# The end of the gate in a graph layer: last product on VectorE, a three-part split, and the residual added through TensorE

**Trace summary.** How to read it: one execution, slowest core, us unless ns; L and a number is a source line. 1 busy time by engine, 2 the same in 40 slices (tenths; PEclk the granted TensorE clock), 3 DMA queues, 4 the chain that set the end, 5 groups by cost and what they waited for, 6 DMA issues and landing times.

```text
span 1334.0 us, 24333 instructions
## 1 busy us (share of the span) xinstructions
PE 1286.0 (96%) x10108; PEld 1119.7 (84%) x10108; DVE 978.7 (73%) x1771; ACT 786.3 (59%) x1298; POOL 215.8 (16%) x108
## 2 busy tenths in 40 slices
PE   9999999999999989999999999999999999999998
PEld 8999644699844479889988999889999999988986
DVE  8775677775677788688878668967677777779555
ACT  3455888645698756566747455645455554447344
POOL 0210587300297600002021001010000000000100
PEclk9999999999999999999999999999999999999899
DMA  9275356145354324152464452444455555233200
GB/s 362 74 251 188 128 180 163 38 141 176 134 188 121 95 96 161 45 210 64 186 238 143 177 183 91 165 157 155 165 178 186 195 190 178 72 129 144 84 1 25
DMA packets 31120, 195.35 MB, mean 146 GB/s; under 512 B 4241, under 2 KB 4369, under 8 KB 15010
## 3 DMA queue, kind: packets, MB, share of 16 engines
q1 hardware_dynamic: 31010, 193.79, 42.9%
HBM read 183.55 MB, written 3.93 MB: 141 GB/s over the span
## 4 chain that ended last, share of the span: by engine, by line
PE 80%; DVE 9%; ACT 6%; POOL 3%; issue 1%; DMA 1%; POOLq 0%; SPq 0%; DVEq 0%; ACTq 0%
PE PS L370 63%; PE PS L1177 6%; PE PS L1186 4%; PE PS L375 3%; PE PS L777 2%; POOL WK L1388 2%; DVE WL L313 1%; POOL WL L320 1%; ACT WH L306 1%; DVE SM L634 1%; ACT PS L1255 1%; PE PS L1534 1%; DMA RT<-AS 1%; PE PS L1522 0%; ACT WK L2100 0%
## 5 line engine op out<-in xcount | busy, mean ns | idle before, releaser
L313 DVE TENSOR_TENSOR WL<-w,WH 128x768 fp32r<-128x768 f32 x366 | 352.6, 974 | 156.6 <-ACT WH L306 154.6
L306 ACT ACTIVATE WH<-w 128x768 fp32r<-128x768 f32 x381 | 315.6, 841 | 242.4 <-PE PS L370 236.3
L370 PE MATMUL PS<-XS,WH 128*128 128x256 f32 x2256 | 407.3, 283 | 2.4 <-DVE XS L584 1.4
L370 PEld LDWEIGHTS PS<-XS,WH 128*128 128x128 f32 x2256 | 347.0, 188 | 7.2 <-issue 2.8
L370 PE MATMUL PS<-XS,WL 128*128 128x256 f32 x1128 | 317.4, 281 | 0.0
L370 PEld LDWEIGHTS PS<-XS,WL 128*128 128x128 f32 x1128 | 212.4, 188 | 0.0
L1313 DVE TENSOR_TENSOR WK<-PS,WK 128x1024 f32<-128x1024 f32 x128 | 151.6, 1220 | 51.5 <-ACT PS L1255 51.5
L1388 POOL TENSOR_TENSOR WK<-WK 128x1024 f32<-128x1024 f32 x64 | 152.9, 2392 | 195.4 <-ACT WK L1252 195.4
L370 PE MATMUL PS<-WH,GS 128*128 128x256 f32 x864 | 160.8, 284 | 4.8 <-issue 1.4
L1255 ACT ACTIVATE PS<-PS 128x1024 f32<-128x1024 f32 x128 | 127.3, 1012 | 25.5 <-PE PS L1177 20.5
L370 PEld LDWEIGHTS PS<-WH,GS 128*128 128x128 f32 x864 | 135.7, 190 | 7.6 <-issue 4.0
(11 more groups left out here) (295 smaller groups left out, 2073.6 us busy)
## 6 DMA issues: line engine op xcount, KB each, us to landing
w<-f2W_in SPq DMA_DIRECT2D x40, 1152.0 KB, 5.5
w<-Wrel_in SPq DMA_DIRECT2D x12, 1152.0 KB, 7.0
WK<-qrep_in SPq DMA_DIRECT2D x16, 768.0 KB, 6.1
w<-f1Wi_in SPq DMA_DIRECT2D x8, 1152.0 KB, 6.4
w<-f1Wo_in SPq DMA_DIRECT2D x8, 1152.0 KB, 5.2
w<-f3Wqkv_in SPq DMA_DIRECT2D x6, 1152.0 KB, 14.8
RT<-qg_rows SPq DMA_DIRECT2D x16, 384.0 KB, 6.5
RT<-AS SPq DMA_DIRECT2D x32, 192.0 KB, 6.8
```

Source lines behind the costliest of these rows:

```text
L306: A.e.activation(w_hi(i), w_raw(i), ACT.Copy).then_inc(*hi("w", i))
L313: V.e.tensor_tensor(w_lo(i), w_raw(i), w_hi(i), ALU.subtract).then_inc(*lo("w", i))
L370: ins = T.e.matmul(o, l, r, start=i == 0 and first, stop=i == n - 1 and last, skip_group_check=lint)
```

**Timings so far.**

| | before |
|---|---|
| median of 3 runs | 1336.73 us (1336.16 to 1338.02) |
| the profiled execution's own time | 1335.77 us |
| its span | 1334.0 us |
| PE busy | 1286.0 us (96%) |
| DVE busy | 978.7 us (73%) |
| ACT busy | 786.3 us (59%) |
| POOL busy | 215.8 us (16%) |
| chain that ended last | PE 80%, DVE 9%, ACT 6%, POOL 3% |

**Computes.**

```python
def _gate(h, q, Wg, bg, Wq, bq):              # h 256x768, q 8x64x768
    h3 = h.reshape(B, N, F)                   # B=8, N=32, F=768
    hg = jnp.einsum('bnf,gf->bng', h3, Wg[:, :F])
    qg = jnp.einsum('blf,gf->blg', q, Wg[:, F:]) + bg
    attn = jax.nn.sigmoid(hg[:, :, None, :] + qg[:, None, :, :])
    qi = jnp.einsum('bnlf,blf->bnf', attn, q)
    alpha = jax.nn.sigmoid(jnp.einsum('bnf,gf->bng', h3, Wq[:, :F])
                           + jnp.einsum('bnf,gf->bng', qi, Wq[:, F:]) + bq)
    hn = alpha * jnp.tanh(qi) + (1.0 - alpha) * h3
    return hn.reshape(B * N, F)
...
h = jax.nn.relu(_rgcn(x, W_rel1, W_root1, b1, src, dst, edge_type))
h = _gate(h, query_embs, Wg, bg, Wq, bq)
h = jax.nn.relu(_rgcn(h, W_rel2, W_root2, b2, src, dst, edge_type))
h = _gate(h, query_embs, Wg, bg, Wq, bq)
...
x = x + _L0_gnn_ref(_layernorm(x, axis=-1), ...)
x = x + _L0_ffn_ref(_layernorm(x, axis=-1)[None], ...)[0]
```

**Modification.**

- For the last of the 32 pairs VectorE multiplies part 1 too, out of PSUM (`weigh_both`); GpSimd does 31 pairs.
- Parts 1 and 2 of a pair change double banks on odd pairs (`place`), and TensorE selects in the order 0, 2, 1.
- `qiT` is split in three pieces, columns 0 to 192, 192 to 224 and 224 to 256; GpSimd subtracts the first. The last batch's sums are copied ahead of the second piece's subtraction.
- Behind the second gate, chunks 1 and 2 of x are put into PSUM by TensorE with an identity (`nodes_x`), the new state is added there by matmuls with the identity in place of transposes, and ScalarE copies the result to x (`nodes_copy`). Chunk 0 is still added by VectorE. VectorE takes all statistics after the last state.
- One `bridge` of the gate is left out, and `warm` ahead of the layer norm has 4 products and not 5. In the feed-forward block the third weight tile's preparation comes after the affine step.

```diff
@@ -25,4 +25,4 @@
 NEDGE_T = 32
-WARM = (5, 8, 8, 8, 8, 6, 5)
-BRIDGE = {"gate": (2, 2, 3), "f0c": (4, 5, 5), "g3": (4,), "f3": (2, 5), "one": (9, 14)}
+WARM = (4, 8, 8, 8, 8, 6, 5)
+BRIDGE = {"gate": (2, 3), "f0c": (4, 5, 5), "g3": (4,), "f3": (2, 5), "one": (9, 14)}
 GADD = 6
@@ -931,2 +931,6 @@
         SP = [PS[:, 1024 * (1 + i):1024 * (2 + i)] for i in range(3)]
+
+        def place(p, q):
+            return 3 - q if q and p % 2 else q
+
         GR = [RT[:, 1536 * i:1536 * (i + 1)] for i in range(2)]
@@ -935,3 +939,3 @@
         QA = wk(7680, n=384)
-        QI = ((0, 224), (224, 256))
+        QI = ((0, 192), (192, 224), (224, 256))
         zsum = col("zsum")
@@ -1105,3 +1109,3 @@
         def prod(n, p, q):
-            return pool if q == 1 else vec, "prod" + n, p, q
+            return pool if q == 1 and p < NPR - 1 else vec, "prod" + n, p, q
 
@@ -1174,4 +1178,4 @@
                     j = 2 * (p % 4) + u
-                    o = bank_at(2 + 2 * q + i, ("sg" + n, p, q, i),
-                                (act, "sig" + n, p, q) if q == 1 else (vec, "prod" + n, p, q))
+                    o = bank_at(2 + 2 * place(p, q) + i, ("sg" + n, p, q, i),
+                                (act, "sig" + n, p, q) if q == 1 and p < NPR - 1 else (vec, "prod" + n, p, q))
                     ins = T.e.matmul(o, PK[:, j * P:(j + 1) * P], GR[b % 2][:, c:c + 512], start=True, stop=True)
@@ -1214,3 +1218,3 @@
             for p in range(2, NPR):
-                for q in range(3):
+                for q in (0, 2, 1):
                     select(p, q)
@@ -1223,6 +1227,10 @@
                 sums(p, 1)
-                bridge("gate" + n, p - NPR + 2, 0)
+            if n == "1":
+                bridge("gate" + n, 0, 0)
+            else:
+                nodes_x(1)
             turn_q(7)
-            bridge("gate" + n, 2, 0)
-            T.wait_ge(vec, "lower", "qi" + n, 1)
+            bridge("gate" + n, 1, 2)
+            T.wait_ge(pool, "lower", "qi" + n, 0)
+            T.wait_ge(vec, "lower", "qi" + n, 2)
             for f in range(6):
@@ -1238,2 +1246,4 @@
             nodes(n, 1)
+            if n == "2":
+                nodes_x(2)
 
@@ -1249,8 +1259,8 @@
                 A.wait_ge(pe, "sel" + n, p, q)
-                if q == 1:
+                if q == 1 and p < NPR - 1:
                     free_sg(A, n, p)
-                    A.e.activation(SG[p % NSG][:, :, 1024:1536], SP[q].rearrange("p (u n) -> p u n", u=2),
+                    A.e.activation(SG[p % NSG][:, :, 1024:1536], SP[place(p, q)].rearrange("p (u n) -> p u n", u=2),
                                    ACT.Sigmoid).then_inc(*act("sig" + n, p, q))
                 else:
-                    A.e.activation(SP[q], SP[q], ACT.Sigmoid).then_inc(*act("sig" + n, p, q))
+                    A.e.activation(SP[place(p, q)], SP[place(p, q)], ACT.Sigmoid).then_inc(*act("sig" + n, p, q))
 
@@ -1269,3 +1279,3 @@
             for i, (n0, n1) in enumerate(QI):
-                A.wait_ge(vec, "qi" + n, (6, 7)[i])
+                A.wait_ge(vec, "qi" + n, 5 + i)
                 act_upper(ASv[:, 0, :, n0:n1], qiT[:, :, n0:n1], "qi" + n, i)
@@ -1283,2 +1293,4 @@
                 nodes_act(1)
+            else:
+                nodes_copy(1)
 
@@ -1312,5 +1324,11 @@
                 free_sg(V, n, p)
-                V.e.tensor_tensor(SG[p % NSG][:, q // 2, 0:1024], SP[q], GQ[p // 4 % 2][:, 0:1024],
+                V.e.tensor_tensor(SG[p % NSG][:, q // 2, 0:1024], SP[place(p, q)], GQ[p // 4 % 2][:, 0:1024],
                                   ALU.mult).then_inc(*vec("prod" + n, p, q))
 
+            def weigh_both(p):
+                V.wait_ge(act, "sig" + n, p, 1)
+                V.e.tensor_tensor(SG[p % NSG][:, :, 1024:1536], SP[place(p, 1)].rearrange("p (u n) -> p u n", u=2),
+                                  GQ[p // 4 % 2][:, 1024:1536].unsqueeze(1).broadcast_to((P, 2, 512)),
+                                  ALU.mult).then_inc(*vec("prod" + n, p, 1))
+
             feed_vec(gh + 6)
@@ -1328,2 +1346,4 @@
                 weigh(p, 0)
+                if p == NPR - 1:
+                    weigh_both(p)
                 if p < 2:
@@ -1337,5 +1357,5 @@
                     sum_out(p // 4 - 1)
-            for i, (n0, n1) in enumerate(QI):
-                if i:
-                    sum_out(7)
+            sum_out(7)
+            for i, (n0, n1) in tuple(enumerate(QI))[1:]:
+                if i == 2:
                     q_in(7)
@@ -1354,5 +1374,7 @@
             for f in range(6):
+                if f == 5 and n == "2":
+                    renew(4)
                 V.wait_ge(pe, "w", qq_ + f)
                 V.e.tensor_tensor(aT[:, f, :], aT[:, f, :], ps("al" + n, f)[:, 0:256], ALU.add).then_inc(*vec("pre" + n, f))
-                if f:
+                if f and (f < 5 or n == "1"):
                     renew(f - 1)
@@ -1363,7 +1385,4 @@
                     x_lower("2", 0)
-                if f == 4 and n == "2":
-                    nodes_vec(0)
-                    nodes_stat(0)
                 if f == 5 and n == "2":
-                    nodes_vec(1)
+                    nodes_vec(0)
             if n == "1":
@@ -1383,3 +1402,3 @@
             qq_ = FIRST["qq" + n]
-            for p in range(NPR):
+            for p in range(NPR - 1):
                 s = SG[p % NSG][:, :, 1024:1536]
@@ -1391,2 +1410,6 @@
                     feed_pool(qq_ + p - 3)
+            n0, n1 = QI[0]
+            G.wait_ge(act, "upper", "qi" + n, 0)
+            G.e.tensor_tensor(ASv[:, 1, :, n0:n1], qiT[:, :, n0:n1], ASv[:, 0, :, n0:n1],
+                              ALU.subtract).then_inc(*pool("lower", "qi" + n, 0))
 
@@ -1394,9 +1417,29 @@
 
-            b = bank_at(c, ("nd" + n, c), (vec, "lower", "hN2", c) if n == "1" else (vec, "xadd", c))
             T.wait_ge(vec, "hnew" + n, 2 * c + 1)
+            if n == "1" or c == 0:
+                i = c if n == "1" else 1
+                b = bank_at(i, ("nd" + n, c), (vec, "lower", "hN2", c) if n == "1" else (vec, "xadd", c))
+            else:
+                b = ps("nd" + n, c)
             for m in range(2):
                 for k in range(2):
-                    ins = tr(b[:, m * 256 + k * P:m * 256 + (k + 1) * P], hT[:, 2 * c + k, m * P:(m + 1) * P])
+                    o, h = b[:, m * 256 + k * P:m * 256 + (k + 1) * P], hT[:, 2 * c + k, m * P:(m + 1) * P]
+                    if n == "1" or c == 0:
+                        ins = tr(o, h)
+                    else:
+                        ins = mm(o, [(h, ident)], False, m == 1 and k == 1, True)
             ins.then_inc(*pe("nd" + n, c))
 
+        def nodes_x(c):
+
+            b = bank_at((1, 0, 2)[c], ("nd2", c), (act, "xadd", c))
+            T.wait_ge(x_in, "x")
+            for m in range(2):
+                ins = mm(b[:, m * 256:(m + 1) * 256], [(ident, x3[:, m, c * 256:(c + 1) * 256])], m == 0, False, True)
+            ins.then_inc(*pe("ndx", c))
+
+        def nodes_copy(c):
+            A.wait_ge(pe, "nd2", c)
+            act_copy(x3[:, :, c * 256:(c + 1) * 256], ps("nd2", c).rearrange("p (m f) -> p m f", m=2), "xadd", c)
+
         def nodes_act(c):
@@ -1443,5 +1486,6 @@
             gate_vec("2")
-            nodes_stat(1)
-            nodes_vec(2)
-            nodes_stat(2)
+            for c in range(3):
+                if c:
+                    V.wait_ge(act, "xadd", c)
+                nodes_stat(c)
 
@@ -1772,4 +1816,4 @@
         def l0ffn_act():
-            A.wait_ge(vec, "xadd", 2)
             fetch("f0a", ACT.Sqrt)
+            nodes_copy(2)
             A.wait_ge(vec, "f0a", "moments", 1)
@@ -1781,4 +1825,4 @@
             fetch("f0bthen", ACT.Sigmoid)
-            feed_act(fq + NPAIR - 1)
             affine_act("nT0", "f0g1", "f0b1")
+            feed_act(fq + NPAIR - 1)
             A.wait_ge(pe, "z0")
@@ -1861,5 +1905,5 @@
             V.e.reciprocal(once, once).then_inc(*vec())
+            affine_vec("nT0", "f0g1", "f0b1")
             feed_vec(fq + NPAIR - 1)
             V.wait_ge(vec)
-            affine_vec("nT0", "f0g1", "f0b1")
             for m in range(2):
```

More of the change, by code:

```diff
@@ L1363, in gate_vec @@
                     x_lower("2", 0)
-                if f == 4 and n == "2":
+                if f == 5 and n == "2":
                     nodes_vec(0)
-                    nodes_stat(0)
-                if f == 5 and n == "2":
-                    nodes_vec(1)
             if n == "1":
@@ L1781, in l0ffn_act @@
             fetch("f0bthen", ACT.Sigmoid)
+            affine_act("nT0", "f0g1", "f0b1")
             feed_act(fq + NPAIR - 1)
-            affine_act("nT0", "f0g1", "f0b1")
             A.wait_ge(pe, "z0")
```

**Predicted.** The prediction took TensorE's waits for other engines at both gate ends as the limit. Gains of 1.5 + 1.2 + 1.4 = 4.1 us gave 1332.6 us, between 1329.5 and 1335.5.

**Effect.** About level: a run takes 0.49% less time than it did.

| | before | after |
|---|---|---|
| median | 1337.72 us (1336.16 to 1338.91, 5 runs) | 1330.39 us (1329.05 to 1332.45, 5 runs) |
| ratio after to before | | 0.9951, 95% interval 0.9939 to 0.9962 |
| profiled execution's own time | 1335.77 us | 1329.05 us |
| span | 1334.0 us | 1327.3 us |
| PE busy | 1286.0 us | 1280.3 us |

A forecast was written before the change was run, and what follows sets the result against it.

The forecast's parts named there:

- The gate ends: Ends of both gates: VectorE's faster last product and the copy starting at once gain 1.5 us in the first, 1.2 in the second.
- The tail from the copy on: Gate end, from the copy of the last sums to the first alpha product: stays at 2.6 us.
- The two matmuls that carry x: Second gate's end: they stand ahead of the last transposes and keep back about 0.3 us, leaving 1.2 us gained.
- The pairs: Pairs in the gates: TensorE idles only 1.5 us ahead of its selects; a pair keeps 3.2 us, the rotation gives nothing.
- Behind the second gate: From the second gate to the affine step: last state about 1.4 us sooner, 1.25 us gained, plus 0.15 us from the weight tile.
- the statistics bunched behind it: Behind the second gate's last state: bunched statistics count against the 1.4 us, two under matmuls and ScalarE's copy; 1.25 us remain.
- the weight tile's place: Feed-forward block: preparing the weight tile behind the affine step gains 0.15 us more.
- The slower outcome: Pairs: new select order delays ScalarE's sigmoids 0.1 us in each of 60, costing 6 us, about 1338 us; slower: chance 0.05.

**Why the prediction was right in its range and wrong in the pairs.**

The prediction said 1332.6 us from a gain of 4.1 us: 1.5 us at the first gate's end, 1.2 us at the second's, 1.4 us behind it, and nothing in the pairs. Measured were 1330.39 us, in its range of 1329.5 to 1335.5, and 6.6 us by the ratio. By the trace the three places took 3.9 of the 4.1 us; the pairs, put at nothing, took another 2.0 us, which is most of what the sum lacks.

The main cause, and the largest part of the gain, is the end of the two gates: the large subtraction left VectorE's queue, the copy of the last sums moved ahead of what was left of it, and VectorE took the last product. From the seventh batch's copy to the first alpha product it was 13.45 and 13.44 us before and is 12.18 us in both gates after, 2.5 us in all. It took both moves. With the old split, the large subtraction on VectorE and the copy behind it put back, the stretch took 14.61 and 14.25 us, TensorE's clock at the alpha products fell from 1.00 to 0.84 and 0.75, and the kernel took 1337.56 us, a ratio to before of 1.0008 (0.9997 to 1.0018): nothing of the gain was left, and the gate ends were longer than before the change. With the last product put back on GpSimd alone the stretch took 12.75 and 12.88 us and the kernel 0.9952 of before.

Point by point:

- **The gate ends, 2.7 us predicted, 2.5 us measured: right in size and mechanism, with the two moves counted together.** The prediction had VectorE's product bring the last sums sooner and the copy freed from the subtraction, and put the copy 9.3 us after the seventh one in the second gate; it came after 9.31 us, and 10.86 us before. Alone, the moves are not worth their shares. The product is worth 0.57 and 0.70 us, given the new split. The split is worth 2.43 and 2.07 us, given the new product. Against the kernel before, the new split and copy with the product still on GpSimd gave 0.70 and 0.56 us (with the pairs' new order, which costs at this place), and the new product with the old split lost 1.16 and 0.81 us, since a product on VectorE also delays the reduction and all that followed it in the old order.
- **The tail from the copy on, said to stay at 2.6 us: wrong by 0.3 us.** It took 2.88 us in both gates. A subtraction of 192 elements on VectorE took 1.08 us there and 0.36 us where GpSimd was idle; the reduction stood behind it.
- **The two matmuls that carry x, 0.3 us: too much.** The first gate has no such matmuls, and both gates' tails are the same within 0.01 us. The last transposes of the second gate do begin 0.2 us later behind the copy, but the reduction waits for the long subtraction anyway.
- **The pairs, said to keep their 3.2 us (measured 3.26 before): this step failed.** Four pairs went from 13.05 to 12.90 us, and from the first select to the seventh copy the gates gained 1.14 and 0.83 us. The prediction read TensorE's idle time before the selects, 1.5 us in 62, as all there was to gain. That sum hardly changed, to 1.4 us; what changed is ScalarE, whose wait for the part selected third stood inside a merged row of two sigmoids. These took 1.94 to 2.14 us and now take 1.93. Order and rotation only work together. With the order alone four pairs took 13.83 us and the kernel 1.0034 of before (1.0020 to 1.0048). The net is less than the pairs show: with order and rotation both undone the end of a gate was 0.5 to 0.6 us shorter, and the kernel took 0.9953 of before, not to be told from 0.9951.
- **Behind the second gate, 1.25 us to the moments and 0.15 us behind them: right in sum, 1.04 and 0.37 us measured.** The fifth state now comes ahead of the sixth sum, and two additions are off VectorE. Counted from the first alpha product the last state was ready 1.52 us sooner, where 1.4 was said, but from it to the moments it took 2.95 us and not 2.47: the statistics bunched behind it cost 0.48 us, not the 0.15 us that the prediction's terms leave for them. TensorE's wait for the last state fell from 3.35 to 0.50 us, and its clock in the stretch behind is 1.00 where it was 0.67 in 484 to 488 us. The 0.37 us are the weight tile's place: with the tile ahead again, the stretch took 5.11 us and not 4.74, at a clock of 1.00. The prediction gave its 0.15 us without a working. With the tile ahead, ScalarE's and VectorE's affine steps end 4.9 and 5.0 us after the moments; without it VectorE's ends after 3.96 us and ScalarE's, the later, after 4.69.
- **The slower outcome, if the new order delayed the sigmoids by 0.1 us a pair: did not come.** Without the rotation the loss does come: four pairs take 13.83 us against 13.05 before the change, 0.2 us a pair.

The table explains 6.1 of the 6.7 us of span up to the product behind the affine step, 0.2 us of them ahead of the first gate, in code that is the same. The other 0.6 us lie in the unchanged rest of 842 us and are not explained; the same rest took 840.8 to 843.1 us in the six kernels with a part undone. Undoing the pairs' order and rotation, the product's move or the way x is added each cost less than the times can resolve, whose intervals are 0.13 to 0.19% to either side, so their shares rest on one trace each.

**What to carry to other kernels.**

On an in-order engine, look at what stands ahead of the instruction that ends the stage. A large subtraction whose result is needed only later stood ahead of a copy of 0.56 us on which everything waited. While it stood there, speeding up the last product made the gate's end longer (by 1.16 and 0.81 us); once it was out of the way, the faster product gave 0.57 and 0.70 us. When parts are reordered over a fixed set of banks, work out for each what it then waits for: the order that feeds the consumer can make the producer wait for a slower reader, unless the banks rotate along.

**What the runs showed of the hardware.**

In the gate ends of the six kernels that have the new split, twelve places in all, a VectorE subtraction with both inputs in SBUF did not end before a GpSimd subtraction in SBUF that had begun earlier. VectorE's and GpSimd's timeline of the changed kernel, first gate:

```profile
247.31 2.65 POOL L1413 TENSOR_TENSOR AS<-XN,AS 128x1152 fp32r<-128x1152 f32 x1 [3.61 <-ACT AS L580]
...
248.61 0.56 DVE L576 COPY WK<-PS 128x384 f32<-128x384 f32 x1 [0.51 <-PE PS L1190]
249.08 1.08 DVE L584 TENSOR_TENSOR AS<-XN,AS 128x192 fp32r<-128x192 f32 x1
...
251.06 0.36 DVE L584 TENSOR_TENSOR AS<-XN,AS 128x192 fp32r<-128x192 f32 x1 [0.43 <-ACT AS L580]
```

GpSimd ends at 249.96, VectorE's subtraction at 250.16. With the pairs' order and rotation undone they ended at 250.74 and 250.95 (0.85 us long), with the product on GpSimd at 254.34 and 254.56 (0.64 us long): always 0.20 to 0.22 us behind GpSimd, whatever the start. The copy out of PSUM in the same span kept its 0.56 us. It goes the other way too: later in the changed kernel, at 597.76 us, GpSimd began a subtraction while VectorE had one of this kind running until 598.18; GpSimd's took 2.13 us, and the same one alone behind it 1.83. The Trainium skill, page SBUF — State Buffer, section "Who interferes with whom", says that a VectorE instruction with two SBUF inputs contends with a GpSimd instruction that reads SBUF, as its second input comes through a shared read interface. By that rule the trace agrees, in the three lengths and in the copy that was not held.

The clock is the other. With the old split put back, TensorE waited 2.39 us ahead of the last transposes of the first gate, and its granted clock was 0.51 in the next 2.5 us, the lower of its two levels of 1.2 and 2.4 GHz; in the second gate it waited 1.97 us, and the clock was 0.63 in 470 to 474 us. With x added on VectorE again, a wait of 3.35 us was followed by 0.74. In the changed kernel, where the longest waits at the first gate's end and behind the second were 1.08 and 1.63 us, it stayed at 1.00. The length of a single wait doesn't tell it: with the weight tile ahead of the affine step a wait of 1.98 us was followed by 1.00 (486.4 to 492 us).
